# Moving the issue of the middle-part transfers of q and k, for batches 0 to 2, from SP to ScalarE

## The diff under test

For batches 0 to 2 the two copies of the middle part of k and of q leave SP's list, and a new step `send_k` or `send_q` on ScalarE issues them right behind the step `mid_k` or `mid_q` that writes the part. It waits for its own engine's write (`mid_done`) and for the cleared tiles. The order of all other steps stays, on every engine, and batches 3 to 7 are as before. Four issues per batch move, twelve in all.

```diff
     "sp": """
-        load.0.0 load.0.1 load.0.5 load.0.3 load.0.6 load.0.7 load.0.8 load.0.4 load.0.2 lo_k.0.0 mid_k.0.0 hi_k.0.0
-        hi_q.0.0 mid_q.0.0 lo_q.0.0 hi_k.1.0 hi_q.1.0 mid_q.1.0 mid_k.1.0 lo_k.1.0 lo_q.1.0 send_max.0.0 lo_k.2.0
-        mid_q.2.0 hi_k.2.0 lo_q.2.0 mid_k.2.0 hi_q.2.0 send_max.1.0 hi_k.3.0 zero_max.3.0 mid_k.3.0 mid_q.3.0 hi_q.3.0
...
+        load.0.0 load.0.1 load.0.5 load.0.3 load.0.6 load.0.7 load.0.8 load.0.4 load.0.2 lo_k.0.0 hi_k.0.0 hi_q.0.0
+        lo_q.0.0 hi_k.1.0 hi_q.1.0 lo_k.1.0 lo_q.1.0 send_max.0.0 lo_k.2.0 hi_k.2.0 lo_q.2.0 hi_q.2.0 send_max.1.0
+        hi_k.3.0 zero_max.3.0 mid_k.3.0 mid_q.3.0 hi_q.3.0 lo_q.3.0 lo_k.3.0 send_max.2.0 hi_k.4.0 mid_k.4.0 hi_q.4.0
...
     "act": """
         clear.0.0 clear_v.0.0 xnT.0.0 act_q.0.0 clear.0.3 xnT.1.0 act_kv.0.0 act_q.1.0 hi_k.0.0 act_kv.1.0 mid_k.0.0
...
+        send_k.0.0 o1T.0.0 vs.0.0 clear_v.0.1 clear.0.1 x2nT.0.0 xnT.2.0 hi_q.0.0 o1T.1.0 act_q.2.0 mid_q.0.0 send_q.0.0
+        clear_v.0.2 act_kv.2.0 hi_k.1.0 clear.0.4 mid_k.1.0 send_k.1.0 vs.1.0 clear.0.2 x2nT.1.0 o1T.2.0 hi_q.1.0
+        clear.0.5 xnT.3.0 mid_q.1.0 send_q.1.0 hi_k.2.0 act_q.3.0 act_kv.3.0 vs.2.0 x2nT.2.0 mid_k.2.0 send_k.2.0
+        clear_v.0.3 hi_q.2.0 max_hi.0.0 o1T.3.0 mid_q.2.0 send_q.2.0 hi_k.3.0 xnT.4.0 vs.3.0 act_q.4.0 mid_k.3.0 exp.0.0
...
+            def send_middle(n):
+                def go(b, _):
+                    act.wait_ge(mid_done[n], b.count(1, 1))
+                    act.wait_ge(cleared, min(2 * b.c + 2, 6))
+                    for slot, held in enumerate(SLOTS[n]):
+                        if held == 1:
+                            nc.scalar.dma_start({"q": qs, "k": ks}[n][b.third][slot:P:8, :, :], parts[n][b.par][:, 1, :]).then_inc(mid_in[n][b.third], 16)
+                return go
```

More of the change, by code:

```diff
@@ L11 @@
 HALF = H // 2
+FIRST = 3
 SLOTS = {"q": (0, 0, 0, 1, 1, 2), "k": (0, 1, 2, 0, 1, 0)}
@@ L37 @@
     "sp": """
-        load.0.0 load.0.1 load.0.5 load.0.3 load.0.6 load.0.7 load.0.8 load.0.4 load.0.2 lo_k.0.0 mid_k.0.0 hi_k.0.0
-        hi_q.0.0 mid_q.0.0 lo_q.0.0 hi_k.1.0 hi_q.1.0 mid_q.1.0 mid_k.1.0 lo_k.1.0 lo_q.1.0 send_max.0.0 lo_k.2.0
-        mid_q.2.0 hi_k.2.0 lo_q.2.0 mid_k.2.0 hi_q.2.0 send_max.1.0 hi_k.3.0 zero_max.3.0 mid_k.3.0 mid_q.3.0 hi_q.3.0
[L41 to L45, removed]
+        load.0.0 load.0.1 load.0.5 load.0.3 load.0.6 load.0.7 load.0.8 load.0.4 load.0.2 lo_k.0.0 hi_k.0.0 hi_q.0.0
+        lo_q.0.0 hi_k.1.0 hi_q.1.0 lo_k.1.0 lo_q.1.0 send_max.0.0 lo_k.2.0 hi_k.2.0 lo_q.2.0 hi_q.2.0 send_max.1.0
+        hi_k.3.0 zero_max.3.0 mid_k.3.0 mid_q.3.0 hi_q.3.0 lo_q.3.0 lo_k.3.0 send_max.2.0 hi_k.4.0 mid_k.4.0 hi_q.4.0
+        lo_q.4.0 zero_max.4.0 mid_q.4.0 lo_k.4.0 send_max.3.0 lo_k.5.0 mid_k.5.0 zero_max.5.0 hi_k.5.0 hi_q.5.0
+        mid_q.5.0 lo_q.5.0 zero_max.6.0 send_max.4.0 hi_k.6.0 mid_k.6.0 hi_q.6.0 mid_q.6.0 lo_q.6.0 lo_k.6.0
+        send_max.5.0 store_out.0.0 mid_k.7.0 lo_k.7.0 hi_k.7.0 zero_max.7.0 hi_q.7.0 mid_q.7.0 lo_q.7.0 send_max.6.0
+        store_out.1.0 store_out.2.0 send_max.7.0 store_out.3.0 store_out.4.0 store_out.5.0 store_out.6.0 store_out.7.0
     """,
@@ L62 @@
         clear.0.0 clear_v.0.0 xnT.0.0 act_q.0.0 clear.0.3 xnT.1.0 act_kv.0.0 act_q.1.0 hi_k.0.0 act_kv.1.0 mid_k.0.0
[L63 to L81, removed]
@@ L82 @@
-        skip.7.1 hidT.7.0
+        send_k.0.0 o1T.0.0 vs.0.0 clear_v.0.1 clear.0.1 x2nT.0.0 xnT.2.0 hi_q.0.0 o1T.1.0 act_q.2.0 mid_q.0.0 send_q.0.0
+        clear_v.0.2 act_kv.2.0 hi_k.1.0 clear.0.4 mid_k.1.0 send_k.1.0 vs.1.0 clear.0.2 x2nT.1.0 o1T.2.0 hi_q.1.0
+        clear.0.5 xnT.3.0 mid_q.1.0 send_q.1.0 hi_k.2.0 act_q.3.0 act_kv.3.0 vs.2.0 x2nT.2.0 mid_k.2.0 send_k.2.0
+        clear_v.0.3 hi_q.2.0 max_hi.0.0 o1T.3.0 mid_q.2.0 send_q.2.0 hi_k.3.0 xnT.4.0 vs.3.0 act_q.4.0 mid_k.3.0 exp.0.0
@@ new lines @@
+        act_kv.4.0 exp.0.1 exp.0.2 x2nT.3.0 max_hi.1.0 exp.0.3 exp.0.4 hi_q.3.0 outT.0.0 exp.1.0 mid_q.3.0 hi_k.4.0
+        o2T.0.0 exp.1.1 o1T.4.0 exp.1.2 exp.1.3 xnT.5.0 max_hi.2.0 act_q.5.0 exp.1.4 mid_k.4.0 x3T.0.0 vs.4.0 tap.0.0
+        outT.1.0 x2nT.4.0 act_kv.5.0 hi_q.4.0 exp.2.0 tap.0.1 mid_q.4.0 tanh_r.0.0 exp.2.1 o2T.1.0 tanh_g.0.0 exp.2.2
+        hi_k.5.0 o1T.5.0 tap.0.2 max_hi.3.0 exp.2.3 tanh_g.0.1 exp.2.4 mid_k.5.0 skip.0.0 xnT.6.0 relu7.0.0 outT.2.0
+        vs.5.0 exp.3.0 x2nT.5.0 act_q.6.0 exp.3.1 hi_q.5.0 hidT.0.0 skip.0.1 act_kv.6.0 mid_q.5.0 exp.3.2 o2T.2.0
@@ new lines @@
+        exp.3.3 x3T.1.0 max_hi.4.0 hi_k.6.0 tap.1.0 o1T.6.0 tanh_r.1.0 mid_k.6.0 vs.6.0 exp.3.4 tap.1.1 tap.1.2 outT.3.0
+        xnT.7.0 tanh_g.1.0 x2nT.6.0 act_q.7.0 hi_q.6.0 exp.4.0 mid_q.6.0 act_kv.7.0 exp.4.1 skip.1.0 tanh_g.1.1 hi_k.7.0
+        skip.1.1 o2T.3.0 exp.4.2 max_hi.5.0 relu7.1.0 exp.4.3 o1T.7.0 vs.7.0 hidT.1.0 exp.4.4 mid_k.7.0 exp.5.0 outT.4.0
+        x3T.2.0 exp.5.1 x2nT.7.0 tanh_r.2.0 hi_q.7.0 exp.5.2 tanh_g.2.0 mid_q.7.0 x3T.3.0 exp.5.3 o2T.4.0 tanh_r.3.0
+        skip.2.0 skip.2.1 max_hi.6.0 tap.2.0 tanh_g.2.1 tap.2.1 tap.2.2 tanh_g.3.0 tap.3.0 exp.5.4 tap.3.1 outT.5.0
@@ new lines @@
+        exp.6.0 hidT.2.0 relu7.2.0 exp.6.1 exp.6.2 tanh_g.3.1 x3T.4.0 exp.6.3 skip.3.0 tanh_r.4.0 o2T.5.0 skip.3.1
+        max_hi.7.0 relu7.3.0 tanh_g.4.0 exp.6.4 tap.3.2 outT.6.0 tap.4.0 tanh_g.4.1 exp.7.0 hidT.3.0 tap.4.1 exp.7.1
+        skip.4.0 relu7.4.0 tap.4.2 o2T.6.0 x3T.5.0 exp.7.2 tanh_r.5.0 skip.4.1 exp.7.3 tanh_g.5.0 tap.5.0 exp.7.4
+        tap.5.1 hidT.4.0 outT.7.0 skip.5.0 skip.5.1 tap.5.2 relu7.5.0 x3T.6.0 tanh_g.5.1 tanh_r.6.0 o2T.7.0 tanh_g.6.0
+        hidT.5.0 tap.6.0 tap.6.1 tap.6.2 x3T.7.0 tanh_g.6.1 tanh_r.7.0 skip.6.0 tap.7.0 tanh_g.7.0 skip.6.1 relu7.6.0
@@ L83 @@
+        tap.7.1 hidT.6.0 tanh_g.7.1 skip.7.0 tap.7.2 relu7.7.0 skip.7.1 hidT.7.0
     """,
@@ L702, in copy_hidT @@
                 nc.scalar.copy(hidT[b.par][:, :, :].rearrange("p i s -> p (i s)"), bank_of("ffn", b)[:, :]).then_inc(hidT_done, 1)
-            program("act", {"clear": clear, "clear_v": clear_v, "xnT": copy_xnT, "act_q": act_q, "act_kv": act_kv, "o1T": copy_o1T, "x2nT": copy_x2nT,
+            program("act", {"send_k": send_middle("k"), "send_q": send_middle("q"), "clear": clear, "clear_v": clear_v, "xnT": copy_xnT, "act_q": act_q, "act_kv": act_kv, "o1T": copy_o1T, "x2nT": copy_x2nT,
                             "hi_q": high_part("q", pe_q2, scale), "mid_q": middle_part("q"),
```

## The computation

```python
q = (query @ Wq.T).reshape(B, S, H, Dh).transpose(0, 2, 1, 3)
k = (key_value @ Wk.T).reshape(B, S, H, Dh).transpose(0, 2, 1, 3)
scores = jnp.einsum('bhqd,bhkd->bhqk', q, k) * Dh ** (-0.5)
scores = jnp.where(causal, scores, -jnp.inf)
attn = jax.nn.softmax(scores, axis=-1)
out = jnp.einsum('bhqk,bhkd->bhqd', attn, v)
...
x = x + self_attention(_layernorm(x))
x = x + cross_attention(_layernorm(x), ctx)
x = x + ffn(_layernorm(x))
```

## Where the time went without the edit

| | |
|---|---|
| time, median of 2 | 180.84 us (180.77 to 180.91) |
| profiled execution: own time, span | 181.22 us, 179.5 us |
| busy: PE / DVE / ACT / POOL | 89% / 79% / 71% / 47% of the span |
| copies `ks<-kparts`, `qs<-qparts` | 48 each, 64 KB, 2.0 us from issue to landing |
| DMA packets of the dynamic queue | 22.8% of 16 engines' span |
| chain that ended last | PE 58%, SP queue 11%, ACT 10%, issue 8%, DMA 5% |

### Its profile

One profiled execution on the slowest core, in us unless ns is written; L12 is line 12 of the kernel. 1 busy time (PEld: TensorE's weight loads), 2 busy tenths in 40 slices (PEclk: granted clock), 3 DMA queues, 4 the chain that ended last, 5 costly groups with the idle time before them and its releaser, 6 DMA issues.

```text
span 179.5 us, 7215 instructions
## 1 busy us (share of the span) xinstructions
PE 158.9 (89%) x2682; PEld 117.9 (66%) x2682; DVE 141.2 (79%) x464; ACT 127.0 (71%) x283; POOL 84.1 (47%) x165
## 2 busy tenths in 40 slices
PE   6998588888787988999999999999899999998663
PEld 6987366564465666875888676877577668675343
DVE  2335889999975998999899989998978766868831
ACT  7267388673953868877886778848967879974670
POOL 5536354321112411174564165241844476698893
PEclk9999879999999999999999999999999999999999
DMA  5548222320332231321241033122310001010102
GB/s 143 163 151 262 62 63 70 75 64 4 83 84 52 70 85 23 96 57 24 58 101 30 16 86 88 38 49 59 81 36 23 14 7 29 5 33 0 33 0 58
DMA packets 20267, 11.11 MB, mean 62 GB/s; under 512 B 3188, under 2 KB 19956, under 8 KB 20232
## 3 DMA queue, kind: packets, MB, share of 16 engines
q1 hardware_dynamic: 20232, 10.66, 22.8%
HBM read 3.10 MB, written 1.05 MB: 23 GB/s over the span
## 4 chain that ended last, share of the span: by engine, by line
PE 58%; SPq 11%; ACT 10%; issue 8%; DMA 5%; POOL 3%; DVE 3%; POOLq 0%; ACTq 0%; DVEq 0%
PE self_bank L930 13%; PE pv_bank L930 10%; SPq L362 9%; PE soft_pair L930 9%; PE ffn_bank L930 7%; PE cross_bank L930 6%; PE max_pair L930 6%; DMA ks<-kparts 3%; ACT probs L632 2%; PE self_bank L934 2%; PE pv_bank L1103 1%; SPq L379 1%; DMA qs<-qparts 1%; ACT hidT L702 1%; PE ffn_bank L1139 1%
## 5 line engine op out<-in xcount | busy, mean ns | idle before, releaser
L823 DVE TENSOR_REDUCE negmax<-max_pair 128x4 f32<-128x1024 f32 (+3 forms) x56 | 49.9, 915 | 7.5 <-PE max_pair L930 7.4
L632 ACT ACTIVATE probs<-soft_pair 128x1024 f32<-128x1024 f32 x40 | 41.1, 1027 | 10.8 <-PE soft_pair L930 10.3
L474 POOL TENSOR_TENSOR rstd<-vareps,exponent 128x2 f32<-128x2 f32 x24 | 17.1, 714 | 33.5 <-DVE vareps L738 33.3
L930 PE MATMUL pv_bank<-probs,vs 128*32 128x128 f32 (+3 forms) x512 | 19.1, 301 | 0.2 <-DVE x L855 0.2
L507 POOL TENSOR_TENSOR shared<-shared,tapped 128x256 f32<-128x256 f32 x24 | 17.5, 731 | 2.2 <-ACT tapped L666 1.5
L930 PEld LDWEIGHTS pv_bank<-probs,vs 128*32 128x32 f32 x512 | 13.4, 110 | 5.7 <-issue 2.0
L930 PE MATMUL max_pair<-later_key,eye 64*64 64x128 bf16 (+1 forms) x224 | 11.2, 237 | 5.4 <-DMA ks<-kparts 2.4
L930 PE MATMUL max_pair<-ks,qs 64*64 64x128 bf16 (+3 forms) x512 | 15.8, 230 | 0.0
L930 PE MATMUL soft_pair<-qs,ks 64*64 64x128 bf16 (+3 forms) x512 | 15.8, 230 | 0.0
L930 PEld LDWEIGHTS max_pair<-later_key,eye 64*64 64x64 bf16 x224 | 5.3, 104 | 12.2 <-issue 5.2
L515 POOL TENSOR_TENSOR hid<-hraw,cw 128x256 f32<-128x256 f32 x16 | 9.8, 613 | 4.7 <-DVE hraw L908 3.4
(11 more groups left out here) (180 smaller groups left out, 406.0 us busy)
## 6 DMA issues: line engine op xcount, KB each, us to landing
ks<-kparts SPq DMA_DIRECT2D x48, 64.0 KB, 2.0
qs<-qparts SPq DMA_DIRECT2D x48, 64.0 KB, 2.0
out_dram<-result SPq DMA_DIRECT2D x8, 128.0 KB, 2.1
ctxin<-ctxT_dram SPq DMA_DIRECT2D x1, 896.0 KB, 11.0
xin<-x_dram SPq DMA_DIRECT2D x1, 768.0 KB, 13.0
W<-weights_dram SPq DMA_DIRECT2D x1, 710.5 KB, 5.7
qs<-maxparts SPq DMA_DIRECT2D x32, 4.0 KB
xin<-x_dram SPq DMA_DIRECT2D x2, 128.0 KB, 2.2
```

What stands on the lines that cost most here:

```text
L474: nc.gpsimd.tensor_tensor(t["rstd"][b.par][:, :], t["vareps"][:, :], exponent[:, :], ALU.pow).then_inc(rstd_done[n], 1)
L632: nc.scalar.activation(probs[b.par][u][:, :, :], soft_pair[:, :].rearrange("p (r x) -> p r x", r=2), ACT.Exp).then_inc(exp_done, 1)
L823: nc.vector.tensor_reduce(negmax[:, :, first:first + n, t], of_unit(max_pair, 64 * t + 64, n, at), AX.X, ALU.max, negate=True).then_inc(ma ...
L930: return nc.tensor.matmul(out, lhsT, rhs, start=start, stop=stop, skip_group_check=True)
```

## Measured

New time over old: 1.030, so slower.

The kernel became slower: 185.86 us (median of 11) against 180.27 us for the kernel before on the same chip (median of 10), ratio 1.030 (95% interval 1.025 to 1.036). The profiled execution took 184.84 us, its span is 183.1 us against 179.5. The predicted time was 183.5 us, the range 180.3 to 186.2; the likeliest class given, within 2%, didn't come. Ratios leave the slower executions of a kernel out, so that a ratio can differ from that of the two medians.

The account below looks back on a forecast made before the run. ScalarE (24 to 34 us) and SP's copy issuing (41 to 54 us) were taken to bound the chain where the change acts, TensorE the rest. 4.9 us later, less 1.7 gained, less 0.5 for gaps: 2.7 us, 183.5 us, range 180.3 to 186.2.

Parts of the forecast that it names:

- the likeliest class given, within 2%: Whole kernel: a time within 2% of the kernel before, chance 0.65; slower by over 2% had 0.32, faster 0.03.
- ScalarE's delay: Issue pairs behind six small copies on ScalarE: 4.9 us later in sum, the shift staying to the end.
- The size of a pair: Two issues on ScalarE, at SP's 0.6 us each: 1.2 us, about 1.3 us with the wait for its own write.
- 0.5 us taken up by gaps: Other gaps in the kernel were to take up 0.5 us of the 4.9 us delay.
- The gain of 1.7 us from a shorter list on SP: Batch 2: four fewer SP issues let the last copy start some 2.4 us sooner, ending TensorE's 1.89 us wait; 1.7 us gained.
- three issues of 2.72 us: SP's list before the change: three issues held SP 2.72 us with a wait between, read as about 0.6 us each.
- The rival that nothing is given back: Batch 2: late ScalarE also delays its parts and exponentials, 180.84 + 4.9 = 185.7 us; slower by over 2% had chance 0.32.

## Review

### Why the prediction was half right

**The main cause.** The change makes the kernel 3.0% slower (185.86 against 180.27 us) because ScalarE, which has almost no gap between 24 and 34 us and lies on the path there, now spends time on issuing transfers, a pair of them behind each of six small casts. Copies on ScalarE of about the same length, in place of the issues, cost as much: with all transfers on SP as before and six such busy copies the kernel took 185.65 us. With the middle copies left out it took 179.46 us, and with the six busy copies put in besides 184.96 us. Three of the six pairs, those in the stretch with almost no gaps, cost 4.3 us by themselves (184.78 against 180.44 us). About 1 us of the 5.6 us goes with a lower clock of TensorE.

**That ScalarE's delay is the larger term and lasts to the end: right.** In the profiled executions the lag was 3.49 us at the first scores of batch 3 and stayed at 3.5 to 3.6 us to the end; 0.7 us come on top, by which the trace of the change was ahead before its first issue. TensorE follows its fixed order and makes nothing good.

**The size of a pair: slightly low, and nearly made up for by gaps.** The prediction took 1.2 us for two issues, from SP's 0.58 us each, and 1.3 us with the wait for the cast. The issues measured 1.19 to 1.27 us a pair, so the rate carried over from SP to ScalarE. But the distance from the cast to the next instruction grew from 0.32 to 1.75 us, that is by 1.43 us, since an issue that waits for its own engine's write also takes away the overlap of two neighbours. For the three pairs where ScalarE has almost no gap the distances grew by 1.46, 1.20 and 1.43 us, 4.1 us in all; the prediction had 3.8 us for them, and 3.3 us with 0.5 us taken up by gaps. The kernel with these three pairs alone lost 4.3 us by the medians, but five of its six executions were at a mean clock of 0.971 to 0.991. The one at full clock took 183.15 us, 3.4 us over the 179.7 us of the kernel before at full clock. So gaps did take up some of the delay, the sum for these three was about right, and the rest of the 4.3 us goes with the clock, as far as one execution can say.

**The gain of 1.7 us from a shorter list on SP: the step that failed.** It was read at the first scores of batch 2, where TensorE waited 1.89 us for copies, and there it came: the wait is gone in the trace of the change. The prediction took it to last to the end, and it didn't. SP issues in order, and batch 3's copies stand behind the sending of the maxima of batch 1. Before the change this sending was hidden in TensorE's wait (53.29 to 55.5 us, the copies at 55.94). After it, the maxima come late through the delayed ScalarE, the sending ends at 58.87, and the copies start at 58.98 us. With SP's list left as it was and six busy copies on ScalarE the kernel took 185.65 us; the change, with its shorter list, 185.86 us. So in the change none of the 1.7 us is to be seen, though alone, with all middle copies left out, the shorter list is worth 0.9 us by the medians (179.46 against 180.31 us) and 0.8% by the ratio. That exactly nothing is left isn't shown: of the two kernels with busy copies, the one with the shorter list, which has no middle copies at all, took 184.96 us and the other 185.65 us, with four executions each and a spread of over 3 us. Costs and gains were added that can't be: where two delays end at the same place, the later one counts, not their sum.

The reading of SP's list was off in one place too. The prediction took three issues of 2.72 us as about 0.6 us each with a wait between them. There is no wait: one of the three held SP for 1.48 us. Such long issues stand among batch 3's copies as well, one of 1.62 us before and two, of 1.85 and 1.27 us, in the change.

**The rival that nothing is given back.** The prediction named as its strongest way to a time over 2% slower that the late ScalarE also delays the parts and exponentials that batch 2 waits for, and gave 185.7 us. The time came out there, but not quite by that way: batch 2's wait did vanish, and it was the sending of batch 1's maxima, in front of batch 3's copies, that came late. That the number fits to 0.2 us is luck in part. It left out the 0.5 us for gaps, started from 180.84 us where the kernel before then took 180.27 us, and had no clock in it.

**The clock: a term that was missing.** In the profiled execution of the change the granted clock of TensorE from 46 to 50 us was 0.60, between its levels of 1.2 and 2.4 GHz, after TensorE had waited 1.64 us for the maxima:

```profile
42.00:46.00 4.00, 2.12 (x21) 1.11 (x20) 2.99 (x9) 2.14 (x5) 0.34 (x1) 0.97 0.14 34
46.00:50.00 4.00, 4.00 (x44) 2.58 (x48) 2.99 (x9) 1.36 (x4) 0.67 (x1) 0.60 0.37 88
```

These are stretches of the kernel after, columns as busy time of PE, PEld, DVE, ACT and POOL, then granted clock, DMA share and GB/s. Four matmuls of self_bank took 1.21 us there:

```profile
45.74 1.21 PE L939 MATMUL self_bank<-W,o1T 128*128 128x128 f32 x4
```

and 0.71 us at 42.53 us before. The Trainium skill, page "TensorE: Matmul & The Clock Gate", section "What's actually happening", says that activity is what releases the lower clock, and that it is the default; that this fall comes behind a wait of TensorE agrees. But such a wait doesn't bring the fall each time. The kernel with SP's list as before and busy copies on ScalarE had the same wait at the same place, and its clock stayed full (timeline of TensorE, then the stretch):

```profile
44.70 0.25 PE L940 MATMUL max_pair<-later_key,eye 64*64 64x128 bf16 x4 [1.63 <-DVE maxparts L841]
```

```profile
46.00:50.00 4.00, 3.15 (x60) 2.12 (x64) 3.09 (x7) 2.94 (x7) 0.67 (x1) 1.00 0.23 55
```

Over the executions, the change took 183.8 and 184.6 us at a mean clock of 1.0, and 186.3 to 187.6 us at 0.962 to 0.963. The kernel before, run beside the experiments, took 179.25 to 181.58 us in seven executions at 1.0, with a median of 179.7 us. The loss at full clock is thus about 184.2 - 179.7 = 4.5 us, and about 1 us of the 5.6 is the clock, an estimate from few executions. Which of the gaps brings the fall isn't settled: with the pair of k of batch 2 given back to SP the wait of 1.64 us shrank to 0.66 us, yet the clock fell in an earlier stretch, 30 to 38 us, and the time stayed at 185.95 us.

**Together.** 2.7 us were predicted and 5.6 us measured. Without the gain of 1.7 us the prediction's own terms give 4.4 us, and the loss at full clock was about 4.5 us. The remaining 1 us or so is the clock. Both figures at full clock rest on few executions, two of them for the change, so tenths of a microsecond mean nothing here.

### What to carry to other kernels

An issue of a transfer is no free act on a compute engine: count its time (0.6 us here), and the lost overlap with the instruction before it where it waits for that instruction, and look whether the engine has a gap at that place. A wait that ends in one stage is not a gain yet; follow the queue behind it to the next stage that waits for it, and see what was hidden in the old wait. When one edit delays one engine and relieves another, find where the two paths meet and take the later one.

### What the runs showed of the hardware

ScalarE took as long for an issue as SP: 0.54 to 0.70 us for one, and 1.19 to 1.27 us for two of 64 KB, against 1.18 to 1.22 us for two on SP. On SP some single issues held it far longer, as two of batch 3's twelve did in the kernel after (the chain that ended last), and no run shows why:

```profile
60.24 1.85 SPq L362
...
66.56 1.27 SPq L362
```

The transfers stood on a queue of their own (1,728 packets, 0.79 MB on q10), with the same 2.1 us to landing by the page of the kernel after:

```profile
q1 hardware_dynamic: 18504, 9.87, 20.6%
q10 hardware_dynamic: 1728, 0.79, 1.8%
...
ks<-kparts SPq DMA_DIRECT2D x42, 64.0 KB, 2.1
...
ks<-kparts ACTq DMA_DIRECT2D x6, 64.0 KB, 2.1
```

The Trainium skill, page "DMA: Bandwidth & Descriptors", section "Issuing engines are not separate DMA queues", says that the transfers run on the same 16 engines whichever engine starts them, and that only the time to initiate them is saved, usually little. The landing time agrees. The time to initiate is not small here: it is 0.6 us against 2.1 us, and it was moved to the engine that could spare it least.
